# A transformer layer on one core: the output projection in fp16 parts, an earlier negated k, and three projected tiles moved ahead

## The chip, the cores and the metric

The kernel runs on one core of a Trainium2 chip. The core has a matrix engine (TensorE, PE in the rows, with its weight loads as PEld), a vector engine (VectorE, DVE), a scalar engine for functions (ScalarE, ACT), a general engine (GpSimd, POOL) and a queue that issues every DMA of this kernel (SyncE, SP). The engines run side by side and wait for each other by semaphores. The metric is the device time of one execution in microseconds.

## The reference

```python
xn = layernorm(x)                       # x: 4 sequences x 2048 tokens x 256
q, k, v = split(xn @ w_qkv.T)           # 16 heads of 16
q, k = rope(q), rope(k)
o = softmax(q @ k.T / 4) @ v            # for each of the 4 x 16 heads
h = silu(xn @ wg.T) * (xn @ wu.T)       # 768 wide, integer weights / 127
out = x + o @ w_out.T + h @ wd.T
```

All of it is fp32. The kernel splits a number into an fp16 part and an fp16 remainder where it wants fp16 matmuls: a product is then the sum of three products of parts (high x high, high x low, low x high).

## The kernel before

**Preparation (up to about 45 us).** The weights are loaded, scaled by powers of two, split into fp16 parts and turned by TensorE. `w_out` alone is only turned: ScalarE copies it from PSUM in fp32 into `woT` (line 809). VectorE does the scaling and the splits in a chain (lines 1147 to 1239), the last of it `split_lo` (line 1239); then it makes the statistics of block 1 (`row_stats`, `ln_mean`), from which GpSimd computes a scale (`ln_scale`, lines 963 to 992).

**First stage, 16 blocks of 512 tokens (to about 473 us).** Each block makes q, k and v, rotates q and k, writes their fp16 parts to DRAM (`qk_dram`), computes the feed-forward part and stores x plus it as `y_dram`. At its end VectorE splits the last sixth of h (line 1303, both inputs in SBUF), TensorE runs 48 matmuls (line 646) of which the last 18 need that split, VectorE adds x (line 1280), and SP stores the block.

**Second stage, 64 heads of 16 tiles, in steps `c` (one step for one tile).** In step `c` TensorE computes the scores of tile `c` for the row maxima (`max_half`, line 714, two halves of 1024), the scores of the tile 19 steps back for the exponentials (line 785), and the product with v of the tile 21 steps back (`weigh_v`, line 749). VectorE takes the maxima (line 1355). ScalarE takes the exponentials (line 948).

The maxima have to be known before the exponentials of a head begin. GpSimd turns them into three fp16 rows (`split_max`), TensorE turns those (line 775, in step 16h+17), ScalarE copies them, and SP moves them into `q_op` (`load_stab`, line 453). TensorE waits for that DMA at step 16h+19.

In head 0 there is nothing to do beside the maxima, so from tile `DIFF_FROM = 3` on another way is taken: TensorE computes for each half the difference of two score banks, by a matmul with k (line 762) and one with negated k (line 763, `k_neg`); ScalarE takes its positive part (line 934) into `over`, of which there are two; VectorE adds one bank and takes the maximum in one instruction (line 1352). `k_neg` is made by GpSimd at the start of the second stage (line 1099), behind a memset that waits for the last store of `y_dram` (line 1057). ScalarE waits for the same store ahead of its first work of the second stage (line 898).

A finished head is saved by ScalarE from PSUM (`acc_sb`, line 918), its sums go through DRAM, GpSimd multiplies by their inverse (`divide`, line 1095), and SP places it as 16 rows of `oT` (`place_output`, line 461).

**Projection.** `project(q)` (line 685) multiplies 128 tokens of `oT` with `woT`, in fp32, two matmuls of 256 columns. Tiles 48 to 63 belong to the last sequence and need the last head's output. Tiles 0 to 25 are projected in steps 1025 to 1050, one at the end of each, the others behind the steps. Step 1027 is where TensorE waits for the last head's three rows. The last product with v is in step 1044. VectorE adds `y` for two tiles at a time (`add_y`, line 1325).

**The order of SP's queue near the end** is written out (lines 491 to 512): place head 61, load eight blocks of y (`load_y`), move the last head's three rows (`load_stab`), place head 62, store four blocks of the output with three more loads, place head 63, and then store blocks 4 to 15, with the loads of y blocks 11 to 15 between. A load into a buffer waits until the store out of it is done (line 483). Each block is 512 KB.

Of the kernel before, what the change touches and what calls it, by code (L numbers as in the profile page):

```python
# [28 lines left out]
P = 128  # L29
# [46 lines left out]
def layer_program(nc, x, w_qkv, w_out, w_gate, w_up, w_down, cos_tab, sin_tab, ident_in, out, y_dram, qk_dram, inv_dram):  # L76
# [20 lines left out]
    def sem(name):  # L97
        return keep.enter_context(nc.semaphore(name))
# [16 lines left out]
    v_space = sb(keep, "v_space", [P, max(NT * D, (3 * D * D + D * D + 5 * HID * D + (3 * D + 2 * HID) * D) // P)])  # L115
    v_all = v_space[:, 0:NT * D].rearrange("p (t h d) -> p t h d", h=H, d=DH)
    woT = sb(keep, "woT", [P, KT, D])
    exp_scale = sb(keep, "exp_scale", [P, 2])

# [34 lines left out]
    down_max = sb(sa, "down_max", [P, 3, 1])  # L154
    pow_m = sb(sa, "pow_m", [P, 3])
    inv_m = sb(sa, "inv_m", [P, 3])
    scale_m = sb(sa, "scale_m", [P, 3])
# [25 lines left out]
    for nm, rows, cols in (("qkv", 3 * D, D), ("o", D, D), ("d", D, HID), ("gi", HID, D), ("ui", HID, D), ("di", D, HID),  # L183
                           ("dT", HID, D)):
# [9 lines left out]
    wdT32 = nat["dT"]  # L194
    sa.close()
# [9 lines left out]
    over = sb(sB, "over", [P, 2, BANK])  # L205
    sums = sb(sB, "sums", [P, TILES])
# [3 lines left out]
    oT_first = sb(sB, "oT_first", [P, KT, TILES * P])  # L210
# [78 lines left out]
    inv_spread = sem("inv_spread")  # L289
    o_ready = sem("o_ready")  # L290
# [71 lines left out]
    MAT_MAX_READY, H_INV_READY, SCALES_READY, DOWN_SPLIT, LO_MAX_READY = 5, 13, 20, 29, 31  # L362
# [18 lines left out]
    def _(sp):  # L381
# [79 lines left out]
        def place_output(h):  # L461
# [53 lines left out]
    def _(pe):  # L515
# [38 lines left out]
        pe.wait_ge(down_ready, 1)  # L554
        spread_max(down_max[:, 0, 0:1], 2).then_inc(max_full, 1)
# [162 lines left out]
        def step(c):  # L718
# [76 lines left out]
        for q in range(STEPS_B - N1 - 1, NBLK * BLK):  # L795
            project(q)
# [3 lines left out]
    def _(act):  # L800
# [8 lines left out]
        nc.scalar.activation(woT[:, :, :].rearrange("p k e -> p (k e)"), bank(0), ACT.Copy).then_inc(wd_saved, 1)  # L809
# [146 lines left out]
    def _(pool):  # L956
# [95 lines left out]

        pool.wait_ge(down_full, BLK * NBLK)
# [36 lines left out]
        def divide(h):  # L1090
# [18 lines left out]
    def _(dve):  # L1109
# [86 lines left out]
        step_done(nc.vector.tensor_scalar(fix_m[:, 0:2], pow_m[:, 0:2], 1.0 / (W_SCALE * X_SCALE), None, ALU.mult))  # L1196
# [23 lines left out]
        nc.vector.tensor_reduce(down_max[:, 1, :], bank(7)[:, 2 * P:3 * P], AX.X, ALU.max).then_inc(mat_reduced, 1)  # L1220
# [3 lines left out]
        powers(pow_m[:, 2:3], inv_m[:, 2:3], down_max[:, 2, :])  # L1224
        wait_prep()
        step_done(nc.vector.tensor_scalar(scale_m[:, 2:3], inv_m[:, 2:3], W_SCALE, None, ALU.mult))
# [11 lines left out]
        for n in range(2, NSPLIT):  # L1238
            split_lo(n)

        def rope(k, t):
# [15 lines left out]
            for s in range(2):  # L1257
# [3 lines left out]
            nc.vector.tensor_scalar(v_all[:, bass.ds(tile, 1), :, :].rearrange("p a h d -> p (a h d)"), bank(b, D), fix_m[:, 1:2],  # L1261
                                    None, ALU.mult).then_inc(pair_used, 1)
# [145 lines left out]
```

## Time and profile before

| what | time |
|---|---|
| median of 3 runs | 2939.09 us (2939.03 to 2942.41) |
| the profiled execution | 2940.6 us |
| its span, first to last instruction | 2938.8 us |
| TensorE busy | 2871.5 us (98%) |
| VectorE busy | 2671.8 us (91%) |
| ScalarE busy | 2478.5 us (84%) |
| GpSimd busy | 523.0 us (18%) |
| mean granted TensorE clock | 0.989 |

The busy share of TensorE counts matmuls with modelled ends; it is no measure of how fast it could be. The granted clock is a share of 2.4 GHz: 0.50 is the lower level, 1.2 GHz. The 1.8 us between the span and the execution's time lie around the program.

### The profile page before, as it was taken

The numbers are of one execution on the slowest core, as the hardware profiler recorded it, in microseconds if no ns is written. First come the engines' busy times: TensorE is split into PE (matmuls) and PEld (weight loads), VectorE is DVE, ScalarE is ACT, GpSimd is POOL, SyncE is SP. The second block draws the span as 40 slices with busy tenths as digits, with TensorE's granted clock in tenths as the row PEclk, the third lists the DMA queues.
The fourth block names the chain that finished last, engine by engine and source line by source line (L and its number), as shares of the span: only waits on it lengthen the run. The fifth ranks groups of instructions, "written<-read, shape, count | busy, mean of one in ns | idle before, by whom it ended". The sixth has DMA issues, their size and how long they took to land.

```text
span 2938.8 us, 67492 instructions
## 1 busy us (share of the span) xinstructions
PE 2871.5 (98%) x27448; PEld 1062.6 (36%) x27448; DVE 2671.8 (91%) x2938; ACT 2478.5 (84%) x4635; POOL 523.0 (18%) x1086
## 2 busy tenths in 40 slices
PE   6999998999999999999999999999999999999999
PEld 4656664233333333333333333333333333333336
DVE  7667667999999999999999999999999999999952
ACT  4544554999999999999999999999999999999972
POOL 4666673000000000000000000000000000000000
PEclk9999997999999999999999999999999999999999
DMA  3233331011111111111111111111111111111125
GB/s 116 89 92 116 100 94 54 25 32 31 31 31 31 31 31 31 31 31 31 31 31 31 31 31 31 31 31 31 31 31 31 31 31 31 31 31 31 31 64 179
DMA packets 124601, 137.14 MB, mean 47 GB/s; under 512 B 43264, under 2 KB 103296, under 8 KB 124288
## 3 DMA queue, kind: packets, MB, share of 16 engines
q1 hardware_dynamic: 124288, 132.79, 16.6%
q8 instruction: 218, 3.57, 0.5%
q14 instruction: 95, 0.78, 0.1%
HBM read 88.15 MB, written 34.08 MB: 42 GB/s over the span
## 4 chain that ended last, share of the span: by engine, by line
PE 88%; ACT 5%; DVE 4%; issue 2%; DMA 1%; POOL 0%; SPq 0%; DVEq 0%; ACTq 0%; POOLq 0%
PE psum L749 37%; PE psum L714 21%; PE psum L785 17%; PE psum L623 5%; PE psum L594 4%; ACT probs L948 3%; PE psum L696 2%; ACT acc_sb L918 1%; DVE row_max L1355 1%; PE psum L638 1%; ACT hT L842 1%; DVE stats L1114 1%; DVE xnT L1138 1%; DVE h L1271 0%; ACT silu L855 0%
## 5 line engine op out<-in xcount | busy, mean ns | idle before, releaser
L1355 DVE TENSOR_REDUCE row_max<-psum 128x1 f32<-128x1024 f32 x2022 | 2303.0, 1211 | 27.8 <-PE psum L714 27.0
L948 ACT ACTIVATE probs<-psum 128x512 f32<-128x512 f32 x4096 | 2179.1, 595 | 164.3 <-PE psum L785 61.9
L749 PE MATMUL psum<-probs,v_op 128*32 128x256 f32 x15872 | 1297.3, 399 | 0.0
L785 PE MATMUL psum<-q_op,k_op 51*128 51x512 f16 x4096 | 854.9, 381 | 19.1 <-ACT probs L948 15.6
L714 PE MATMUL psum<-k_op,q_op 48*128 48x512 f16 x4070 | 808.2, 389 | 7.2 <-DVE row_max L1355 4.7
L714 PEld LDWEIGHTS psum<-k_op,q_op 48*128 48x128 f16 x4070 | 196.7, 93 | 855.3 <-DVE row_max L1355 537.1
L749 PEld LDWEIGHTS psum<-probs,v_op 128*32 128x32 f32 x15872 | 312.5, 108 | 524.2 <-issue 485.5
L785 PEld LDWEIGHTS psum<-q_op,k_op 51*128 51x128 f16 x4096 | 365.0, 94 | 257.4 <-ACT probs L948 68.0
L1095 POOL TENSOR_TENSOR acc_sb<-acc_sb,inv_rows 128x512 f32<-128x512 f32 x64 | 81.7, 1276 | 1686.7 <-DMA inv_rows<-inv_dram 1686.7
L623 PE MATMUL psum<-xnT,wf 128*128 128x512 f16 x768 | 179.0, 379 | 0.6 <-DVE v_space L1261 0.6
L849 ACT ACTIVATE parts<-qk_rot 128x512 f16<-128x512 f32 x64 | 40.1, 627 | 149.1 <-POOL qk_rot L1018 149.1
L1271 DVE SCALAR_TENSOR_TENSOR h<-psum,h_fix,silu 128x512 f32<-128x512 f32 x96 | 71.9, 749 | 95.7 <-ACT silu L855 95.3
L594 PE MATMUL psum<-wq,xnT 128*128 128x512 f16 (+1 forms) x768 | 129.0, 328 | 9.3 <-DVE y_blk L1280 8.0
L1065 POOL TENSOR_TENSOR ahead<-row_max 128x16 f32<-128x16 f32 x64 | 13.8, 215 | 485.8 <-DVE row_max L1355 460.6
L1030 POOL TENSOR_TENSOR hT<-h,hT 128x512 f16<-128x512 f32 x80 | 94.0, 1183 | 27.3 <-ACT hT L842 27.3
L623 PEld LDWEIGHTS psum<-xnT,wf 128*128 128x128 f16 x768 | 72.3, 98 | 73.2 <-DVE v_space L1261 1.1
L1331 DVE TENSOR_TENSOR y_in<-psum,y_in 128x512 f32<-128x512 f32 x32 | 22.1, 692 | 82.8 <-PE psum L696 82.8
L594 PEld LDWEIGHTS psum<-wq,xnT 128*128 128x128 f16 x768 | 74.5, 98 | 63.4 <-issue 13.2
L855 ACT ACTIVATE silu<-psum,gate_fix 128x512 f32<-128x512 f32 x96 | 66.4, 692 | 34.6 <-PE psum L623 34.6
L646 PE MATMUL psum<-wdT,hT 128*128 128x256 f16 x768 | 86.5, 273 | 0.5 <-POOL hT L1030 0.5
L1018 POOL TENSOR_TENSOR qk_rot<-rot_c,rot_s 128x512 f32<-128x512 f32 x64 | 80.5, 1267 | 13.2 <-DVE rot_s L1258 8.6
L646 PEld LDWEIGHTS psum<-wdT,hT 128*128 128x128 f16 x768 | 75.1, 98 | 9.5 <-issue 1.0
(115 smaller groups left out, 1104.1 us busy)
## 6 DMA issues: line engine op xcount, KB each, us to landing
qk_dram<-staged SPq DMA_DIRECT2D x64, 256.0 KB, 4.9
q_op<-qk_dram SPq DMA_DIRECT2D x128, 128.0 KB
k_op<-qk_dram SPq DMA_DIRECT2D x128, 128.0 KB
x_ln<-in_x SPq DMA_DIRECT2D x16, 512.0 KB, 4.4
x_res<-in_x SPq DMA_DIRECT2D x16, 512.0 KB, 5.3
y_dram<-y_blk SPq DMA_DIRECT2D x16, 512.0 KB, 3.3
k_op<-qk_dram SPq DMA_DIRECT2D x128, 64.0 KB
q_op<-qk_dram SPq DMA_DIRECT2D x128, 64.0 KB
```

Source lines behind the costliest of these rows:

```text
L594: mm = pe.matmul(dst, xnT[:, xp, c, t * P:(t + 1) * P], wqkvT[:, wp, c, e0:e1], start=(c == 0 and n == 0), stop=(c == KT - 1 and n == 2))
L623: mm = pe.matmul(bank(dst), w[:, wp, c, j * P:(j + 1) * P], xnT[:, xp, c, :], start=(c == 0 and n == 0), stop=(c == KT - 1 and n == len(ff ...
L646: mm = pe.matmul(bank(DOWN_BANK[t], D), hT[:, hp, j, t * P:(t + 1) * P], wdT[:, wp, j, :], start=(j == 0 and n == 0), stop=(j == HT - 1 an ...
L714: mm = pe.matmul(bank(2 * half + j), q_op[r:r + ROWS, s, t * P:(t + 1) * P], k_op[r:r + ROWS, s, cols:cols + BANK], start=True, stop=True)
L749: mm = pe.matmul(bank(7)[32 * j:32 * j + 32, n0:n1], v_op[:, h % 2, t, :], probs[:, g3 % PROBS, j * BANK + n0:j * BANK + n1], start=(t == ...
L785: pe.matmul(bank(b), k_op[r:e, h % SLOTS, t * P:(t + 1) * P], q_op[r:e, h % SLOTS, j * BANK:(j + 1) * BANK], start=True, stop=True).then_i ...
L948: nc.scalar.activation(probs[:, g2 % PROBS, j * BANK:(j + 1) * BANK], bank(b), ACT.Exp, scale=to_score).then_inc(s2_used, 1)
L1018: nc.gpsimd.tensor_tensor(qk_rot[:, t % 2, :], rot_c[:, t % 2, :], rot_s[:, t % 2, :], ALU.add).then_inc(qk_ready, 1)
L1030: nc.gpsimd.tensor_tensor(hT[:, 1, j, :], h32[:, j % H_BUFS, :], hT[:, 0, j, :], ALU.subtract).then_inc(hlo_ready, 1)
L1095: nc.gpsimd.tensor_tensor(acc_sb[:, u, :], acc_sb[:, u, :], inv_rows[:, :], ALU.mult).then_inc(o_ready, 1)
L1271: nc.vector.scalar_tensor_tensor(h32[:, j % H_BUFS, :], bank(PAIR_BANK[BLK + j] + 1), h_fix[:, j:j + 1], silu[:, j % 2, :], ALU.mult, ALU. ...
L1355: nc.vector.tensor_reduce(row_max[:, hl % 2, t, half:half + 1], psum[:, 2 * half * BANK:(2 * half + 2) * BANK], AX.X, ALU.max).then_inc(s1 ...
```

## The change

- The projection uses fp16 parts of o and of `w_out`: six matmuls of 256 columns for a tile in place of two in fp32. For that VectorE takes the largest element of `w_out`, scales and splits it in the preparation, and multiplies by `out_fix` when it adds y; v gets a constant scale; GpSimd splits each head's output in two further instructions, into `o_parts`, one buffer, and SP places both parts.
- `k_neg` is made at the end of the first stage. `DIFF_FROM` is 1: the differences begin with the second tile.
- `FILL = 3`: step 1026 projects four tiles in place of one, so that every later step projects a tile that lies three further on.

TensorE at the last head's three rows (steps 1025 and 1026), before; `stab` are the three rows, `probs,v_op` the product with v, `q_op,k_op` the scores, `woT` the projection:

```order
L775 MATMUL psum<-identh,stab 128x128
L785 MATMUL psum<-q_op,k_op 128x512 x2
L749 MATMUL psum<-probs,v_op 32x256 x4
L696 MATMUL psum<-woT,oT_first 128x256 x2
L785 MATMUL psum<-q_op,k_op 128x512 x2
L749 MATMUL psum<-probs,v_op 32x256 x4
L785 MATMUL psum<-q_op,k_op 128x512 x2
L749 MATMUL psum<-probs,v_op 32x256 x4
L696 MATMUL psum<-woT,oT_first 128x256 x2
```

and of the changed kernel at the same place:

```order
L790 MATMUL psum<-identh,stab 128x128
L800 MATMUL psum<-q_op,k_op 128x512 x2
L764 MATMUL psum<-probs,v_op 32x256 x4
L710 MATMUL psum<-woT,oT_first 128x256 x6
L800 MATMUL psum<-q_op,k_op 128x512 x2
L764 MATMUL psum<-probs,v_op 32x256 x4
L800 MATMUL psum<-q_op,k_op 128x512 x2
L764 MATMUL psum<-probs,v_op 32x256 x4
L710 MATMUL psum<-woT,oT_first 128x256 x24
```

The projection of a step has six matmuls, and four tiles stand at the end of step 1026, ahead of the wait in step 1027.

GpSimd between the stages, before, from the last splits of h to the first head's maxima (`ahead`):

```order
L1030 TENSOR_TENSOR hT<-h,hT 128x512 x4
L1057 MEMSET inv_rows 128x512
L1099 TENSOR_SCALAR k_neg<-k_op 128x1024
L1088 COPY v_op<-v_space 128x16x16
L1065 TENSOR_TENSOR ahead<-row_max 128x16
```

and of the changed kernel:

```order
L1048 TENSOR_TENSOR hT<-h,hT 128x512 x4
L1073 TENSOR_SCALAR k_neg<-k_op 128x1024
L1080 MEMSET inv_rows 128x512
L1111 COPY v_op<-v_space 128x16x16
L1088 TENSOR_TENSOR ahead<-row_max 128x16
```

`k_neg` has moved ahead of the memset, and so ahead of the wait for the last store of `y_dram`; it now follows the last split of h at once.

TensorE at the start of the second stage, before (`k_neg` marks the differences):

```order
L646 MATMUL psum<-wdT,hT 128x256 x72
L676 UNCONDITIONAL_BRANCH
L714 MATMUL psum<-k_op,q_op 128x512 x10
L762 MATMUL psum<-k_op,q_op 128x512
L763 MATMUL psum<-k_neg,q_op 128x512
L762 MATMUL psum<-k_op,q_op 128x512
L763 MATMUL psum<-k_neg,q_op 128x512
```

and of the changed kernel:

```order
L658 MATMUL psum<-wdT,hT 128x256 x72
L688 UNCONDITIONAL_BRANCH
L729 MATMUL psum<-k_op,q_op 128x512 x2
L777 MATMUL psum<-k_op,q_op 128x512
L778 MATMUL psum<-k_neg,q_op 128x512
L777 MATMUL psum<-k_op,q_op 128x512
L778 MATMUL psum<-k_neg,q_op 128x512
```

Four matmuls of differences now stand between the two halves of tile 0, and whole scores of two tiles have gone.

The diff, cut to its core:

```diff
-DIFF_FROM = 3
+DIFF_FROM = 1
+FILL = 3
+V_SCALE = 2.0 ** 6
...
+    o_parts = sb(sB, "o_parts", [P, 2, BANK], F16)
+    oT_first = sb(sB, "oT_first", [P, 2, KT, TILES * P], F16)
...
-                sp.dma_start(oT_of(n)[row:row + DH, m * DH // P, j * BANK:(j + 1) * BANK],
-                             acc_sb[32 * j:32 * j + DH, u, :]).then_inc(o_placed, 16)
+                sp.dma_start(oT_of(n)[row:row + DH, :, m * DH // P, j * BANK:(j + 1) * BANK],
+                             o_parts[32 * j:32 * j + DH, :, :]).then_inc(o_placed, 16)
...
             for c in range(KT):
-                mm = pe.matmul(psum[:, 2 * (k % 2) * BANK + t * D:2 * (k % 2) * BANK + (t + 1) * D],
-                               oT_of(k // BLK)[:, c, tok * P:(tok + 1) * P], woT[:, c, :], start=(c == 0), stop=(c == KT - 1))
+                for n, (op, wp) in enumerate(PRODUCTS):
+                    mm = pe.matmul(psum[:, 2 * (k % 2) * BANK + t * D:2 * (k % 2) * BANK + (t + 1) * D],
+                                   oT_of(k // BLK)[:, op, c, tok * P:(tok + 1) * P], woT[:, wp, c, :],
+                                   start=(c == 0 and n == 0), stop=(c == KT - 1 and n == len(PRODUCTS) - 1))
...
             if c > N1:
-                project(c - N1 - 1)
+                done = 0 if c == N1 + 1 else c - N1 - 1 + (FILL if c > N1 + 2 else 0)
+                for q in range(done, c - N1 + (FILL if c >= N1 + 2 else 0)):
+                    project(q)
...
+        pool.wait_ge(pair_full, PAIRS * (NBLK - 1) + BLK)
+        pool.wait_ge(qk_loaded[0], 16 * QK_LOADS)
+        nc.gpsimd.tensor_scalar(k_neg[:, :, :], ...).then_inc(neg_ready, 1)
...
-            nc.gpsimd.tensor_tensor(acc_sb[:, u, :], acc_sb[:, u, :], inv_rows[:, :], ALU.mult).then_inc(o_ready, 1)
+            nc.gpsimd.tensor_tensor(acc_sb[:, u, :], acc_sb[:, u, :], inv_rows[:, :], ALU.mult).then_inc(o_step, 1)
+            pool.wait_ge(o_step, 2 * h + 1)
+            if h >= 1:
+                pool.wait_ge(o_placed, 64 * h)
+            nc.gpsimd.tensor_copy(o_parts[:, 0, :], acc_sb[:, u, :]).then_inc(o_step, 1)
+            pool.wait_ge(o_step, 2 * h + 2)
+            nc.gpsimd.tensor_tensor(o_parts[:, 1, :], acc_sb[:, u, :], o_parts[:, 0, :], ALU.subtract).then_inc(o_ready, 1)
...
+        dve.wait_ge(wd_saved, 1)
+        nc.vector.tensor_reduce(down_max[:, 0, 1:2], woT32, AX.XY, ALU.max, apply_absolute_value=True).then_inc(down_ready, 1)
...
         for n in range(2, NSPLIT):
             split_lo(n)
+        wait_prep()
+        step_done(nc.vector.tensor_tensor(out_fix[:, :], fix_m[:, 1:2], pow_m[:, 3:4], ALU.mult))
+        step_done(nc.vector.tensor_scalar(woT[:, 0], woT32, scale_m[:, 3:4], None, ALU.mult))
+        wait_prep()
+        step_done(nc.vector.scalar_tensor_tensor(woT[:, 1], woT32, scale_m[:, 3:4], woT[:, 0], ALU.mult, ALU.subtract))
+        wait_prep()
...
-            nc.vector.tensor_tensor(y_in[:, b, 2 * u:2 * u + 2, :], bank(2 * (k % 2) + u).rearrange("p (t d) -> p t d", t=2),
-                                    y_in[:, b, 2 * u:2 * u + 2, :], ALU.add).then_inc(res_ready, 1)
+            nc.vector.scalar_tensor_tensor(y_in[:, b, 2 * u:2 * u + 2, :],
+                                           bank(2 * (k % 2) + u).rearrange("p (t d) -> p t d", t=2), out_fix[:, :],
+                                           y_in[:, b, 2 * u:2 * u + 2, :], ALU.mult, ALU.add).then_inc(res_ready, 1)
```

## Rows read from the trace of the kernel before

**Rows 1.** Page, part 4: the chain that ended last, by line.

```profile
PE psum L749 37%; PE psum L714 21%; PE psum L785 17%; PE psum L623 5%; PE psum L594 4%; ACT probs L948 3%; PE psum L696 2%; ACT acc_sb L918 1%; DVE row_max L1355 1%; PE psum L638 1%; ACT hT L842 1%; DVE stats L1114 1%; DVE xnT L1138 1%; DVE h L1271 0%; ACT silu L855 0%
```

**Rows 2.** Chain of waits, last 140 us: start, length (us), engine, line, count.

```profile
2834.28 6.62 DMA q_op<-stabT
...
2844.11 2.01 PE psum L696 x4
...
2885.32 1.06 PE psum L696 x4
...
2895.61 39.06 PE psum L696 x180
```

**Rows 3.** Timeline, last heads: start, us, engine, line, out<-in, count, idle before.

```profile
2825.10 8.28 SPq L484 DMA_DIRECT2D y_in<-y_dram  x8
...
2833.42 1.62 SPq L459 DMA_DIRECT2D q_op<-stabT  x2
...
2895.68 0.60 ACT L918 ACTIVATE acc_sb<-psum 128x512 f32<-128x512 f32 x1 [3.73 <-PE psum L749]
...
2909.44 0.58 SPq L488 DMA_DIRECT2D out_y<-y_in  x1
...
2923.95 0.36 SPq L484 DMA_DIRECT2D y_in<-y_dram  x1
```

**Rows 4.** Windows, last 40 us: us, busy of each engine, clock, DMA share, GB/s.

```profile
2910.00:2920.00 10.00, 10.00 (x48) 8.81 (x47) 4.15 (x6) 0.00 (x0) 0.00 (x0) 1.00 0.97 298
...
2930.00:2939.00 9.00, 4.66 (x22) 3.77 (x20) 2.35 (x4) 0.00 (x0) 0.00 (x0) 1.00 0.89 313
```

**Rows 5.** Timeline, preparation.

```profile
14.23 1.46 POOL L998 CAST v_space<-v_space 128x1536 f32<-128x1536 int32 x1 [2.92 <-DMA v_space<-in_w_down]
...
28.80 1.02 DVE L1229 TENSOR_SCALAR wdT<-v_space,scale_m 128x1536 f16<-128x1536 f32 x1
29.86 1.82 DVE L1231 SCALAR_TENSOR_TENSOR wdT<-v_space,scale_m,wdT 128x1536 f16<-128x1536 f32 x1
```

**Rows 6.** Chain of waits, first 110 us.

```profile
40.13 1.20 issue
```

**Rows 7.** Timeline, from the first stage to the end of head 0.

```profile
466.82 5.40 PE L646 MATMUL psum<-wdT,hT 128*128 128x256 f16 x48 [0.50 <-POOL hT L1030]
466.92 1.15 POOL L1030 TENSOR_TENSOR hT<-h,hT 128x512 f16<-128x512 f32 x1 [0.25 <-ACT hT L842]
...
468.91 0.69 DVE L1303 TENSOR_TENSOR hT<-h,hT 128x512 f16<-128x512 f32 x1 [0.70 <-ACT hT L842]
...
474.51 5.75 DVE L1355 TENSOR_REDUCE row_max<-psum 128x1 f32<-128x1024 f32 x5 [1.77 <-PE psum L714]
...
476.30 0.52 POOL L1057 MEMSET inv_rows<- 128x512 f32 x1 [8.23 <-DMA y_dram<-y_blk]
...
476.99 2.79 POOL L1099 TENSOR_SCALAR k_neg<-k_op 128x1024 f16<-128x1024 f16 x1 [0.16 <-POOL inv_rows L1057]
...
483.32 0.68 DVE L1352 CUSTOM_DVE_ANT_0 over<-psum,over 128x512 f32<-128x512 f32 x1
...
503.71 0.68 DVE L1352 CUSTOM_DVE_ANT_0 over<-psum,over 128x512 f32<-128x512 f32 x1
```

**Rows 8.** Line 1131, first stage: shortest, median, longest ns.

```profile
L1131 DVE TENSOR_SCALAR xn<-x_ln,mv,rs x64: 401/408/1257, 11.3 to 438.1; 128x256 f32<-128x256 f32 x64
```

**Rows 9.** Windows: clock (third from the end) in head 0 and at step 1027.

```profile
474.00:475.00 1.00, 0.61 (x4) 0.12 (x4) 0.49 (x1) 0.00 (x0) 0.00 (x0) 0.95 1.01 347
...
523.00:524.00 1.00, 1.00 (x16) 0.36 (x12) 0.90 (x2) 0.91 (x2) 0.00 (x0) 1.00 0.11 45
...
2840.00:2842.00 2.00, 1.06 (x10) 0.31 (x10) 0.00 (x0) 0.35 (x1) 0.00 (x0) 0.58 0.02 5
```

**Rows 10.** Timeline, maxima of head 63; the multiplication of line 1095 runs from 2821.32 on.

```profile
2807.36 9.13 DVE L1355 TENSOR_REDUCE row_max<-psum 128x1 f32<-128x1024 f32 x8
...
2816.57 13.59 DVE L1355 TENSOR_REDUCE row_max<-psum 128x1 f32<-128x1024 f32 x12
```

More of the change, by code:

```diff
@@ L113, in layer_program @@
     identh = sb(keep, "identh", [P, P], F16)
-    v_space = sb(keep, "v_space", [P, max(NT * D, (3 * D * D + D * D + 5 * HID * D + (3 * D + 2 * HID) * D) // P)])
+    v_space = sb(keep, "v_space", [P, max(NT * D, (3 * D * D + 2 * D * D + 5 * HID * D + (3 * D + 2 * HID) * D) // P)])
     v_all = v_space[:, 0:NT * D].rearrange("p (t h d) -> p t h d", h=H, d=DH)
-    woT = sb(keep, "woT", [P, KT, D])
+    woT = sb(keep, "woT", [P, 2, KT, D], F16)
     exp_scale = sb(keep, "exp_scale", [P, 2])
+    out_fix = sb(keep, "out_fix", [P, 1])
     q_op = sb(keep, "q_op", [P, SLOTS, TILES * P], F16)
@@ L153, in layer_program @@
     mat_max = sb(sa, "mat_max", [P, 3, 2])
[L154 to L157, printed above, removed]
+    down_max = sb(sa, "down_max", [P, 3, 2])
+    pow_m = sb(sa, "pow_m", [P, 4])
+    inv_m = sb(sa, "inv_m", [P, 4])
+    scale_m = sb(sa, "scale_m", [P, 4])
     fix_m = sb(sa, "fix_m", [P, 3])
@@ L194, in layer_program @@
     wdT32 = nat["dT"]
+    woT32 = nat["oT"]
     sa.close()
     sB = ExitStack()
+    k_neg = sb(sB, "k_neg", [P, 2, BANK], F16)
+    over = sb(sB, "over", [P, 2, BANK])
     probs = sb(sB, "probs", [P, PROBS, TILES * P])
     acc_sb = sb(sB, "acc_sb", [P, 2, BANK])
-    k_neg = sb(sB, "k_neg", [P, 2, BANK], F16)
-    over = sb(sB, "over", [P, 2, BANK])
     sums = sb(sB, "sums", [P, TILES])
@@ L216, in oT_of @@
         if n == 0:
-            return oT_first[:, :, :]
-        return v_space[:, (n - 1) * TILES * D:n * TILES * D].rearrange("p (k n) -> p k n", k=KT)
+            return oT_first[:, :, :, :]
+        return v_space[:, (n - 1) * TILES * D:n * TILES * D].bitcast(F16).rearrange("p (a k n) -> p a k n", a=2, k=KT)
     psum = keep.enter_context(nc.psum_tensor("psum", [P, 8 * BANK], F32))
@@ L289, in layer_program @@
     inv_spread = sem("inv_spread")
+    o_step = sem("o_step")
     o_ready = sem("o_ready")
@@ L553, in _ @@
         mm.then_inc(max_full, 1)
-        pe.wait_ge(down_ready, 1)
-        spread_max(down_max[:, 0, 0:1], 2).then_inc(max_full, 1)
+        pe.wait_ge(down_ready, 2)
+        for a in range(2):
+            mm = spread_max(down_max[:, 0, a:a + 1], 2 + a)
+        mm.then_inc(max_full, 1)
         def turn_weights(grp, b):
@@ L689, in project @@
                 pe.wait_ge(s1_used, 2 * N1)
+                pe.wait_ge(prep, OUT_SPLIT)
             if t == 0:
@@ L789, in step @@
             if c > N1:
-                project(c - N1 - 1)
+                done = 0 if c == N1 + 1 else c - N1 - 1 + (FILL if c > N1 + 2 else 0)
+                for q in range(done, c - N1 + (FILL if c >= N1 + 2 else 0)):
+                    project(q)
         run_steps(step)
-        for q in range(STEPS_B - N1 - 1, NBLK * BLK):
+        for q in range(STEPS_B - N1 - 1 + FILL, NBLK * BLK):
             project(q)
@@ L1050, in _ @@
             block_a(k)
+        pool.wait_ge(pair_full, PAIRS * (NBLK - 1) + BLK)
+        pool.wait_ge(qk_loaded[0], 16 * QK_LOADS)
+        nc.gpsimd.tensor_scalar(k_neg[:, :, :], k_op[:, 0, :].rearrange("p (a b n) -> p a b n", a=2, b=2)[:, :, 0, :], -1.0, None,
+                                ALU.mult).then_inc(neg_ready, 1)
         pool.wait_ge(down_full, BLK * NBLK)
@@ L1219, in _ @@
         dve.wait_ge(max_full, 2)
-        nc.vector.tensor_reduce(down_max[:, 1, :], bank(7)[:, 2 * P:3 * P], AX.X, ALU.max).then_inc(mat_reduced, 1)
+        nc.vector.tensor_reduce(down_max[:, 1, :], bank(7)[:, 2 * P:4 * P].rearrange("p (a n) -> p a n", a=2), AX.X,
+                                ALU.max).then_inc(mat_reduced, 1)
         dve.wait_ge(mat_reduced, 2)
@@ L1223, in _ @@
         wait_prep()
[L1224 removed]
+        powers(pow_m[:, 2:4], inv_m[:, 2:4], down_max[:, 2, :])
         wait_prep()
[L1226 removed]
+        step_done(nc.vector.tensor_scalar(scale_m[:, 2:4], inv_m[:, 2:4], W_SCALE, None, ALU.mult))
         step_done(nc.vector.tensor_scalar(fix_m[:, 2:3], pow_m[:, 2:3], QUANT_SCALE / W_SCALE, None, ALU.mult))
@@ L1260, in rope @@
             ins.then_inc(rope_ready, 1)
-            nc.vector.tensor_scalar(v_all[:, bass.ds(tile, 1), :, :].rearrange("p a h d -> p (a h d)"), bank(b, D), fix_m[:, 1:2],
-                                    None, ALU.mult).then_inc(pair_used, 1)
+            nc.vector.tensor_scalar(v_all[:, bass.ds(tile, 1), :, :].rearrange("p a h d -> p (a h d)"), bank(b, D),
+                                    V_SCALE / (W_SCALE * X_SCALE), None, ALU.mult).then_inc(pair_used, 1)
         def gate_up(k, j):
```

15 lines of the change are left out of this document (5 added, 10 removed).

## The prediction

> **What bounds the kernel now.** I read the page's chain first: TensorE with lines 749, 714 and 785 holds three quarters of the path, and the projection, line 696, 2% [rows 1]. The steps of the 64 heads are untouched but for GpSimd, so the change can act in four places only: the preparation, the start of head 0, the wait at step 1027, and what follows it. For each I read the timeline and then the chain of waits. The reader is to see in them that the last 140 us have two bounds one behind the other. Up to the last product with v, at 2895.68 [rows 3], TensorE has no pause longer than the wait at step 1027, and each step has its projection on the path [rows 2]. Behind it the chain still names TensorE for 39.06 us [rows 2], but SP's queue and the windows tell of a second bound of the same length: SP begins with the stores of blocks 4 to 15 only at 2909.44, behind the last head's placing, issues the last load of y at 2923.95 [rows 3], and the DMA engines are 0.97 and 0.89 busy [rows 4]. Twelve stores and five loads of 512 KB are 8.9 MB, at 298 GB/s [rows 4] 29.9 us; from 2909.44 to the end of the span, 2938.8, are 29.4.
>
> **The change part by part**, against the profiled execution (2940.6 us, span 2938.8; the median of the runs is 1.5 lower).
>
> *Preparation.* VectorE gets a scaling and a split of 512 columns behind its last weight split: a third of 1.02 and of 1.82 [rows 5], 0.34 and 0.61, with a tiny product of about 0.15 and three waits of some 0.05: 1.25 us. Then come the statistics for which GpSimd's scale waits. There the chain has 1.20 us of "issue" [rows 6]: GpSimd was not ready when VectorE was. If it still becomes ready at the same moment, some 0.2 is left; if that time follows VectorE, all 1.25. I take +0.2 (0 to 1.3), since "issue" means that nothing in the profile was waited for. The maximum of `w_out` fits into an idle stretch before line 1210.
>
> *Head 0.* Before, the first difference reaches VectorE at 483.32 with tile 3, tile 15 at 503.71 [rows 7]: 1.70 us a tile. Before it lie reductions of 1.15 each (5.75 for 5) and a wait for `k_neg`, which began at 476.99 and took 2.79 [rows 7]. Changed, the two halves of tile 0 end near 476.8 (474.51 + 2 x 1.15). ScalarE's first positive part cannot come before the last store of y has landed, 476.30 by GpSimd's memset [rows 7]; so the first difference reaches VectorE near 477.4, and tile 15 follows 14 x 1.70 later, at 501.2: 2.5 us less. I take -2.3, as four matmuls now stand ahead of tile 0's second half (bounds -3.0 and -1.2, the latter if ScalarE starts a microsecond later).
>
> *The moved k_neg.* It runs on GpSimd from 468.07 (466.92 + 1.15) to 470.86. At 468.91 VectorE wants to split the last h, two SBUF inputs, 0.69 us [rows 7]. The trace before has no such instruction beside GpSimd; the nearest row is line 1131, 0.40 alone and up to 1.26 when it meets GpSimd [rows 8]: held until GpSimd is through. If the split is held so, it ends at 471.6. TensorE needs it after 30 of its 48 matmuls, at 466.82 + 30 x 0.1125 = 470.2 [rows 7], so everything behind is 1.45 later. Bounds 0 and +1.5; I take +1.45, by that row.
>
> *The wait at step 1027.* GpSimd's two new instructions lengthen each head's chain by a cast (a third of 1.46 [rows 5], 0.49), a subtraction (1.15 [rows 7]) and two waits of about 0.1: 1.85. In 62 heads there is room. Not with head 61: its placing stands in SP's queue ahead of eight loads of y, issued from 2825.10 over 8.28 us, and the last head's three rows follow at once at 2833.42 [rows 3] and land at 2840.90, behind the 4 MB [rows 2]. All of it moves by 1.85. The projected tiles do not shorten this wait; they fill it, and leave work out behind step 1044, where it is not the bound. I take +1.85 (0 to 2.5, the cast priced like the subtraction).
>
> *The half clock there.* The clock falls in this wait before [rows 9]. TensorE's idle time now begins about 1.3 us later (five tiles of some 0.69 for two of 1.06) and ends 1.85 later, so it is half a microsecond longer, and I let the clock fall again. The projection of step 1027 took 2.01 [rows 2]; six matmuls at twice 0.1125 and an entry of 0.1 take 1.45: -0.6 (bounds -2.6, if the clock stays up, by an estimate of 2 us from that step's doubled pieces, and +0.3).
>
> *Steps 1028 to 1044.* The projection takes 1.06 of a step [rows 2] but 39.06 / 45 tiles = 0.87 in a row, so 0.19 is entering and leaving. Six fp16 matmuls take 6 x 0.1125 = 0.675, by line 646 with the same shape [rows 7]; with half of the 0.19 it is 0.77, 0.29 less. Fifteen of them lie ahead of the last product with v at full clock: -4.4 (-2.9 with all of the 0.19, -5.8 with none).
>
> *Behind the last product with v.* The placing of the last head ends 1.85 later, by GpSimd; the stores, the loads between them and the last load move with it. After that load eight transfers are left, 4.2 MB, 14.1 us at 298 GB/s, which from 2923.95 is the end of before. So TensorE's 0.19 a tile here buys nothing, and the tail is longer. TensorE let the DMA engines run less than full in the last 9 us, 0.89 to 0.97 [rows 4], 0.7 us, and that goes. I take +1.2 (-0.8 to +1.9).
>
> Sum: 0.2 - 2.3 + 1.45 + 1.85 - 0.6 - 4.4 + 1.2 = **-2.6**: 2938.0 for a profiled execution, 2936.5 beside the median.
>
> **Rivals.**
>
> *TensorE alone bounds the tail.* For it: the chain of waits [rows 2]. Then after the save of the last head come 13.8 (to 2909.44) and 1.85 for the placing, 16 tiles of 0.675, 10.8, and, as before, 4.1 from the end of TensorE's run (2934.67) to that of the span: 30.5 in place of 43.1, without the time in which the placing lands. The last term is then -12.6, the sum -16.4, 2922.7. Against it: the 8.9 MB do not fit into what is left behind 2909.44 + 1.85, and loads wait for stores.
>
> *The clock stays up in head 0.* It began to fall at 474 to 475, after some 2 us without a matmul (472.22 to the first scores, just ahead of 474.51), and is at full again at 523 [rows 7, 9]. With differences from the start the first microseconds are denser. At full clock VectorE would bound a tile, 2 x 0.68 [rows 7], and 14 x (1.70 - 1.36) = 4.8 us more go: 2931.7. Against it: the pause ahead stays.
>
> *GpSimd holds VectorE's reductions (slower).* 1.64 us more of GpSimd a head lie beside the reductions, which set the step. If they were held as line 1131 was [rows 8], 62 heads x 1.64 = 102 us, 3038; from 0.1 us a head on (6 us) it decides. Against it: eight reductions took 9.13, 1.14 each, and twelve with GpSimd's multiplication among them 13.59, 1.13 [rows 10].
>
> The Trainium skill (SBUF — State Buffer, "Who interferes with whom") has it that a VectorE instruction with two SBUF inputs waits for the whole of a GpSimd instruction that reads SBUF, and that a reduction on trn2 never does. By that rule the last split of h is held, as taken above from another instruction's row, without it the sum would be -4.0; and this third rival falls, with which the two rows of reductions agree.
>
> **Numbers.** A measurement of this kernel can tell about 0.2% from no change, 5.9 us. My forecast has 0.75, the tail on TensorE 0.06, the clock 0.13, the held reductions 0.06. Faster by over 0.2% (below 2933.2): 0.06, with 0.10 of the clock's and 0.14 of the forecast's own spread, which reaches there if steps save 0.39 and the wait or the split costs nothing: 0.30. Slower (above 2945): 0.06 and 0.01 of the forecast: 0.07. Same: 0.63. All lower ends together would give -12, all upper ones +3.4; I take 2930 to 2941.5, which holds most of the forecast and of the clock's case.
>
> **What would show it.** Right: GpSimd's scale of block 1 starts within 0.3 us of 41.34; the last split of h ends 2 us later; tile 15's difference 2.3 us earlier against tile 0's first reduction; the last head's rows land 1.85 later after head 63's last reduction; steps 0.29 us shorter; from the save of the last head to the end 44 us and not 31. Wrong: a step as long as before (ScalarE's ring of banks sets it; the sum is then +1.8), a clock at full in head 0, or a last store that waits for TensorE.

## The result, and the profile after

The changed kernel takes 2932.58 us (median of 13 runs, 2931.43 to 2935.97), the kernel before 2939.03 in the same comparison: a ratio of 0.9979, with a 95% interval from 0.9972 to 0.9987. That is 6.45 us less, just beyond the 5.9 us that the prediction took as the least that can be told from no change. The forecast was 2936.5, its range 2930 to 2941.5.

The profiled execution took 2935.97 us and is the slowest of the 13, 3.4 above their median; its span is 2934.2, 4.6 less than before. So some lengths below are longer than in a typical execution. The span can be cut at five instructions that both kernels have, so that each term of the forecast stands beside a measured length (us):

| stretch | before | after | difference | forecast |
|---|---|---|---|---|
| start to VectorE's first reduction of scores | 474.51 | 475.04 | +0.53 | +0.2 and +1.45 |
| to GpSimd's `ahead` of head 0 | 30.84 | 28.64 | -2.20 | -2.3 |
| to GpSimd's `ahead` of head 63 | 2324.89 | 2321.32 | -3.57 | 0 |
| to the next matmul of scores behind the wait in step 1027 | 10.70 | 13.75 | +3.05 | +1.85 |
| to ScalarE's save of the last head | 54.74 | 49.93 | -4.81 | -0.6 and -4.4 |
| to the end of the span | 43.12 | 45.52 | +2.40 | +1.2 |

Line numbers have moved: 714, 749, 785 and 696 of before are 729, 764, 800 and 710 of the changed kernel. Its page, the busy shares and then the chain by line [rows 1]:

```profile
PE 2854.9 (97%) x27582; PEld 1052.0 (36%) x27582; DVE 2667.8 (91%) x2946; ACT 2480.9 (85%) x4639; POOL 636.2 (22%) x1214
...
PE psum L764 37%; PE psum L729 21%; PE psum L800 17%; PE psum L635 5%; PE psum L606 4%; ACT probs L966 3%; ACT acc_sb L936 1%; DVE row_max L1390 1%; PE psum L650 1%; ACT hT L860 1%; DVE stats L1139 1%; PE psum L710 0%; DVE xnT L1163 0%; DVE h L1305 0%; DMA out_y<-y_in 0%
```

The projection (line 696, now 710) went from 2% of the chain to less than half a percent, and stores of the output are in it: the tail of the program no longer hangs on TensorE.

The preparation and the change of stages, from the timeline of the changed kernel (start, us, engine, line, out<-in, count, idle before and what ended it):

```profile
38.56 0.15 DVE L1269 TENSOR_TENSOR out_fix<-fix_m,pow_m 128x1 f32<-128x1 f32 x1
38.63 0.49 DVE L1270 TENSOR_SCALAR woT<-v_space,scale_m 128x512 f16<-128x512 f32 x1
39.15 0.75 DVE L1272 SCALAR_TENSOR_TENSOR woT<-v_space,scale_m,woT 128x512 f16<-128x512 f32 x1
...
41.86 0.26 POOL L995 TENSOR_SCALAR ve<-mv 128x4 f32<-128x4 f32 x1 [7.33 <-DVE mv L1148]
...
468.71 2.78 POOL L1073 TENSOR_SCALAR k_neg<-k_op 128x1024 f16<-128x1024 f16 x1
...
469.56 0.72 DVE L1337 TENSOR_TENSOR hT<-h,hT 128x512 f16<-128x512 f32 x1 [0.69 <-ACT hT L860]
...
475.04 2.36 DVE L1390 TENSOR_REDUCE row_max<-psum 128x1 f32<-128x1024 f32 x2 [1.65 <-PE psum L729]
...
477.48 1.08 ACT L952 ACTIVATE over<-psum 128x512 f32<-128x512 f32 x2 [7.95 <-PE psum L778]
...
478.23 0.69 DVE L1387 CUSTOM_DVE_ANT_0 over<-psum,over 128x512 f32<-128x512 f32 x1 [0.83 <-ACT over L952]
...
502.04 0.69 DVE L1387 CUSTOM_DVE_ANT_0 over<-psum,over 128x512 f32<-128x512 f32 x1
```

The three new instructions of VectorE are 1.4 us long, and GpSimd's scale of block 1 starts at 41.86, 0.5 later than before, now released by VectorE: part of the 1.20 us of "issue" [rows 6] was cover, the rest was not. The last split of h lies wholly beside the negation and takes 0.72, against 0.69 alone [rows 7]; it was not held. The difference of tile 15's first half comes 27.00 after the first reduction, against 29.20 [rows 7].

The wait at step 1027. First SP's queue and the filled-in tiles (timeline), then pieces of the chain of waits (start, us, what), then the windows (length, busy of PE, PEld, DVE, ACT, POOL, clock, DMA share, GB/s):

```profile
2819.34 3.33 SPq L487 DMA_DIRECT2D v_space<-o_parts  x4
...
2822.72 8.40 SPq L494 DMA_DIRECT2D y_in<-y_dram  x8
...
2831.16 2.24 SPq L469 DMA_DIRECT2D q_op<-stabT  x2
...
2831.37 2.79 PE L710 MATMUL psum<-woT,oT_first 128*128 128x256 f16 x24
...
2832.64 6.07 DMA q_op<-stabT
...
2841.93 1.39 PE psum L710 x6
...
2845.75 0.76 PE psum L710 x6
...
2834.00:2838.00 4.00, 0.17 (x2) 0.00 (x0) 0.30 (x1) 0.00 (x0) 0.00 (x0) 1.00 0.71 225
2838.00:2842.00 4.00, 3.25 (x21) 0.74 (x22) 0.00 (x0) 2.14 (x4) 0.00 (x0) 0.52 0.00 1
```

The queue has the order of before [rows 3], with everything later against head 63's last reduction: by GpSimd's two instructions, and because the four DMAs of the placing, each row now in two pieces of 1 KB, took 3.33 us to issue. Before, the same four were issued in 2.43:

```profile
2822.62 2.43 SPq L477 DMA_DIRECT2D v_space<-acc_sb  x4
```

In the changed kernel TensorE is through with the filled-in tiles at 2834.16, goes on at 2838.75, behind the transfer of the rows, and then has the lower of its two clocks, 1.2 GHz. A tile of the projection takes 1.39 there and 0.76 from the next step on, against 1.06 [rows 2].

The tail, by SP's queue, one add of VectorE and three windows:

```profile
2902.25 2.59 SPq L487 DMA_DIRECT2D v_space<-o_parts  x4
2904.89 0.58 SPq L498 DMA_DIRECT2D out_y<-y_in  x1
...
2919.65 0.36 SPq L494 DMA_DIRECT2D y_in<-y_dram  x1
2920.05 8.12 SPq L498 DMA_DIRECT2D out_y<-y_in  x7
...
2910.70 1.41 DVE L1365 SCALAR_TENSOR_TENSOR y_in<-psum,out_fix,y_in 128x512 f32<-128x512 f32 x2 [6.78 <-DMA y_in<-y_dram]
...
2893.00:2903.00 10.00, 10.00 (x94) 8.96 (x93) 6.64 (x10) 0.00 (x0) 3.04 (x3) 1.00 0.06 16
2908.00:2918.00 10.00, 6.62 (x58) 5.25 (x56) 2.82 (x4) 0.00 (x0) 0.00 (x0) 1.00 1.02 330
2923.00:2928.00 5.00, 0.00 (x0) 0.00 (x0) 1.41 (x2) 0.00 (x0) 0.00 (x0) 0.89 1.09 385
```

From 2893 to 2903 TensorE is full and the DMA engines move 16 GB/s, as SP's queue stands at the placing; then they are full, and VectorE's adds, and TensorE behind them, wait for loads of y. The last load is 31.0 behind the save of the last head (2888.68), before 28.3 [rows 3].

### The profile page after: what moved, and what is told of

It reads as the page before. It is cut to its first block, busy times and chain, and to the rows that moved or that the text cites. A ratio compares the mean times of both kernels' runs of the same rounds, so it can differ in the third digit from the quotient of the medians.

```text
span 2934.2 us, 67972 instructions
## 1 busy us (share of the span) xinstructions
PE 2854.9 (97%) x27582; PEld 1052.0 (36%) x27582; DVE 2667.8 (91%) x2946; ACT 2480.9 (85%) x4639; POOL 636.2 (22%) x1214
## 4 chain that ended last, share of the span: by engine, by line
PE 86%; ACT 5%; DVE 4%; issue 2%; DMA 1%; POOL 0%; SPq 0%; POOLq 0%; DVEq 0%; ACTq 0%
PE psum L764 37%; PE psum L729 21%; PE psum L800 17%; PE psum L635 5%; PE psum L606 4%; ACT probs L966 3%; ACT acc_sb L936 1%; DVE row_max L1390 1%; PE psum L650 1%; ACT hT L860 1%; DVE stats L1139 1%; PE psum L710 0%; DVE xnT L1163 0%; DVE h L1305 0%; DMA out_y<-y_in 0%
## 5 line engine op out<-in xcount | busy, mean ns | idle before, releaser
L800 PE MATMUL psum<-q_op,k_op 51*128 51x512 f16 x4096 | 854.4, 381 | 20.7 <-ACT probs L966 15.6
L1088 POOL TENSOR_TENSOR ahead<-row_max 128x16 f32<-128x16 f32 x64 | 13.8, 215 | 365.4 <-DVE row_max L1390 339.6
L1365 DVE SCALAR_TENSOR_TENSOR y_in<-psum,out_fix,y_in 128x512 f32<-128x512 f32 x32 | 23.3, 746 | 74.9 <-PE psum L710 60.2
```

The costliest lines, as they stand in the source:

```text
L800: pe.matmul(bank(b), k_op[r:e, h % SLOTS, t * P:(t + 1) * P], q_op[r:e, h % SLOTS, j * BANK:(j + 1) * BANK], start=True, stop=True).then_i ...
```

## Experiments

Times are medians. In the comparisons of this section the kernel before had 2939.4; the changed kernel's 2932.58 stood beside 2939.03.

**The two halves of the change.** First the projection alone: the changed kernel with

```
-DIFF_FROM = 1
+DIFF_FROM = 3
-FILL = 3
+FILL = 0
```

and the negation back behind the memset.

> Only the projection by fp16 parts of o and w_out: the differences begin with the fourth tile as before, the negated k is made in its old place behind the memset, and no tiles are projected ahead in the last head's wait. Theory: from the landmarks of the two traces, +0.5 in the preparation, 0 in head 0, +3.0 in the wait for the last head's three rows, -4.8 in the steps of the projection, +2.4 behind the last save: +1.1, so 2940 us against 2939. If the 3.6 us that heads 0 to 63 lost in the trace of the changed kernel belong to this part, 2936.5. Rival: the projected tiles in the wait were needed for the gain in the steps; then 2942 or more.

Measured 2935.46, ratio 0.9987 [0.9978, 0.9996]: near the second of the theory's two numbers. Heads 0 to 63 took 2320.57 us, so the gain there came with this half. The wait at step 1027 lasted 12.19 from `ahead`.

Then the other half, on the kernel before: `DIFF_FROM = 1`, and the negation ahead of GpSimd's wait for the last down projection; `k_neg` and `over` lie ahead of `probs` in SBUF, as in the changed kernel.

> The kernel before with nothing but the negated k made in the first stage and the differences from the second tile. Theory: head 0 alone gains, -2.2 us from the first reduction to GpSimd's 'ahead' of head 0 (28.64 against 30.84), and the last split of h is not held (0.72 us beside the negation): 2936.8 against 2939.0. If the 3.6 us over heads 0 to 63 belong to this part, 2933.2. Rival, as in the prediction: the split is held by the negation, the first reduction comes 1.45 later than in the kernel before, and 2938.3 is left.

Measured 2937.15, 0.9989 [0.9980, 0.9998]; head 0 took 28.68, the split 0.73, the heads 2323.09. The median alone would not decide, since the rival's 2938.3 lies within its interval; the trace does: the first reduction comes at 474.15, before at 474.51, so the rival falls, and with it the hold. The halves add up: -4.0 and -2.3 are -6.3, beside -6.45 for the whole.

**The tiles that fill the wait**, the changed kernel with `FILL = 0`:

> The changed kernel without the three tiles projected ahead (one tile a step from step 1025 on). Theory: the tiles lie in a wait that the last head's rows end, and behind the last save it is the DMA engines and SP's queue that set the end: same time as the changed kernel within 1 us, 2932.6. Rival: TensorE bounds the end, and three tiles of 0.76 come back: 2934.9.

Measured 2933.22, 0.9979 [0.9970, 0.9988]: no difference that can be told, though the interval takes in the rival's 2934.9 too. Against the rival speak the traces: TensorE's last matmul ends at 2918.15 of a span of 2931.4 here, and at 2922.00 of 2934.2 in the changed kernel, in both over 12 us ahead of the end. The tiles put work into a wait, and take it out of a tail that TensorE does not bound.

**The wait at step 1027.** In SP's loop the eight loads go behind the last head's rows:

```
             load_stab(h)
+            if h == HEADS - 1:
+                for k in range(Y_BUFS):
+                    load_y(k)
...
-            if h == HEADS - 2:
-                for k in range(Y_BUFS):
-                    load_y(k)
```

> The changed kernel with the eight loads of y issued behind the last head's three rows instead of ahead of them. Theory: what TensorE waits for at step 1027 is SP's queue (eight issues of 1.05 us) and then the 4 MB ahead of the rows; with the rows first they land near 2832.5 instead of 2838.75, TensorE goes on when its tiles end at 2834.2, 4.6 earlier, and the clock no longer falls there, 1.7 less in step 1027: -6.3, 2926.3. Rival: the adds of y then wait for the loads that come later, TensorE waits for them in its turn, and the gain is under 2 us.

Measured 2927.90, 0.9959 [0.9945, 0.9972]. Its timeline (SP's queue and the matmul that waited before) and windows:

```profile
2827.87 1.58 SPq L469 DMA_DIRECT2D q_op<-stabT  x2
...
2829.50 8.37 SPq L494 DMA_DIRECT2D y_in<-y_dram  x8
...
2833.92 0.39 PE L800 MATMUL psum<-q_op,k_op 51*128 51x512 f16 x2
...
2834.00:2838.00 4.00, 4.00 (x36) 1.27 (x36) 1.63 (x3) 2.86 (x6) 0.00 (x0) 1.00 1.09 350
2838.00:2842.00 4.00, 4.00 (x38) 1.79 (x34) 0.00 (x0) 3.82 (x8) 0.00 (x0) 1.00 1.09 348
```

The wait is gone and the clock stays at 2.4 GHz, while the same 4 MB travel. From head 63's `ahead` to the save it takes 56.52 in place of 63.68. It was the order in SP's queue. The medians moved by 4.7, less than the 6.3 expected, which had been worked out from one trace of the changed kernel with one of the longer waits (13.75; 12.14 to 13.98 in the traces with that order).

**The tail.** Blocks of y are stored and loaded in the gaps of the last placing:

```
-        STORED_EARLY = 4
+        STORED_EARLY = 5
...
+        store_and_load(range(STORED_EARLY))
+        place_output(HEADS - 1, lambda: store_and_load([5]), lambda: store_and_load([6, 7]))
+        store_and_load(range(8, NBLK))
```

Here `store_and_load` stores a block and issues the load that its buffer allows, and the two functions are called behind the DMAs of the sums and of the spread rows.

> The changed kernel with another order in SP's queue behind the last steps: five blocks of y stored ahead of the last head's placing instead of four, a sixth between its sums and its reciprocals, two more while its rows of reciprocals travel, each with the load that its buffer allows. Theory: behind the last save the end is set by SP's queue and the DMA engines, which are nearly idle (0.02 to 0.10) for 16 us and then full; moved into that gap, three to four transfers of 1.7 us leave the end, and TensorE bounds it by 16 tiles behind the landing of the placing: 45.5 us from the last save to the end become 36 to 39, 2924 to 2927. Rival: the four small transfers of the placing wait behind the blocks of y in the DMA engines, the placing ends later by as much, and the gain is under 3 us.

Measured 2925.92, 0.9952 [0.9939, 0.9966]; 38.8 from the save to the end, as forecast. But the rival's mechanism is there too, smaller than its price. SP's queue (the store of the reciprocals, and the first DMA that waits for its landing) and TensorE's last tiles:

```profile
2891.90 0.78 SPq L480 DMA_DIRECT2D inv_dram<-inv_sum  x1
2896.53 1.71 SPq L483 DMA_DIRECT2D inv_rows<-inv_dram  x4
...
2908.37 13.52 PE L713 MATMUL psum<-woT,v_space 128*128 128x256 f16 x96 [3.98 <-DMA v_space<-o_parts]
```

The store of 8 KB landed 4.6 us after its issue, behind 1 MB of y. The Trainium skill (DMA: Bandwidth & Descriptors, "Queues, rings and completion order") says that the descriptors of a ring are consumed in its order; this row and the rows of step 1027 agree. TensorE then waited 3.98 for the placing.

Both orders together:

> The changed kernel with both orders: the last head's rows ahead of the eight loads, and the blocks of y stored in the gaps of the last placing. Theory: the two waits are apart, so the gains add: 4.7 and 6 to 9 from 2932.6, 2919 to 2922. Rival: what is won ahead of the last save only lets the transfers begin earlier, and the loads, now later, hold the adds: no better than the better of the two.

Measured 2920.03, 0.9935 [0.9921, 0.9948]: the gains add. Then the same with no block between the sums and the reciprocals:

```
-        place_output(HEADS - 1, lambda: store_and_load([5]), lambda: store_and_load([6, 7]))
-        store_and_load(range(8, NBLK))
+        place_output(HEADS - 1, lambda: None, lambda: store_and_load([5, 6]))
+        store_and_load(range(7, NBLK))
```

> As the kernel with the rows first and the stores in the gaps, but with no block between the sums and the reciprocals: two stores and two loads lie in the time of the spread rows, the others behind the placing. Theory: in the kernel with a block there, the store of the reciprocals landed 4.6 us after its issue (1.4 in the changed kernel), behind 1 MB, and TensorE waited 3.83 for the placing; without it the placing lands some 2 to 3 us earlier and TensorE bounds the end: 2917 to 2918. Rival: the blocks that are now later make the DMA engines the bound, 2920 as before.

Measured 2918.73, 0.9932 [0.9918, 0.9945], 0.7 above the expected upper end. The intervals of the two kernels overlap, so the 1.3 us between them rest on the traces. TensorE's last tiles in the kernel with a block there:

```profile
2901.23 12.26 PE L713 MATMUL psum<-woT,v_space 128*128 128x256 f16 x96 [3.83 <-DMA v_space<-o_parts]
```

and without it SP's queue, TensorE's last tiles and a window among them:

```profile
2886.51 0.35 SPq L480 DMA_DIRECT2D inv_dram<-inv_sum  x1
...
2887.94 2.33 SPq L483 DMA_DIRECT2D inv_rows<-inv_dram  x4
...
2900.20 10.65 PE L713 MATMUL psum<-woT,v_space 128*128 128x256 f16 x96 [1.21 <-DMA v_space<-o_parts]
...
2902.00:2907.00 5.00, 5.00 (x49) 4.49 (x47) 2.80 (x4) 0.00 (x0) 0.00 (x0) 1.00 1.08 372
```

The reciprocals land after 1.4 us, TensorE waits 1.21, and the same 96 matmuls take 10.65 at full clock where they took 12.26. Now the DMA engines and TensorE are full together, and 35.5 is left behind the save, 37.4 with the block. This version is 13.9 us faster than the changed kernel and 20.7 faster than the kernel before.

**Does GpSimd hold the split?** Beside the negation it did not. The changed kernel with another instruction ahead of the negation:

```
+        pool.wait_ge(hlo_ready, HT * NBLK - 2)
+        nc.gpsimd.tensor_tensor(over[:, :, :], h32[:, 2:4, :], h32[:, 2:4, :], ALU.mult)
```

> The changed kernel with one more GpSimd instruction just ahead of the negation: a product of two fp32 inputs in SBUF, 128x1024, written to a tile that nothing reads before it is overwritten. It lies beside the last split of h on VectorE (two SBUF inputs). Theory: as beside the negation, the split is not held: 0.7 us, first reduction at 475.0. Rival: it was the form of the negation (one fp16 input) that did not hold it; beside this one it takes until GpSimd is through, 1.5 us or more, and the first reduction comes at 476 or later.

One run, 2932.53. Its timeline:

```profile
468.74 1.89 POOL L1072 TENSOR_TENSOR over<-h 128x1024 f32<-128x1024 f32 x1
470.60 3.22 POOL L1075 TENSOR_SCALAR k_neg<-k_op 128x1024 f16<-128x1024 f16 x1
...
469.61 1.57 DVE L1339 TENSOR_TENSOR hT<-h,hT 128x512 f16<-128x512 f32 x1 [0.70 <-ACT hT L860]
```

The rival is right about the split: it ends at 471.18, 0.55 behind the end of the fp32 product (470.63), and the negation, which begins beside it, takes 3.22 and not 2.78. The first reduction comes at 475.76, 0.7 later than in the changed kernel and just short of the rival's 476. So the form of GpSimd's instruction makes the difference. The product has two inputs in SBUF and fp32, the negation one and fp16; which of the two counts, no run separates. The Trainium skill (SBUF — State Buffer, "Who interferes with whom") has it that a VectorE instruction with two SBUF inputs contends with a GpSimd instruction that reads SBUF: it did beside a product of fp32 tiles, and did not beside an fp16 negation that was already running. The measurement decides: the form of the neighbour has to be tried.

**Where heads 0 to 63 gained.** GpSimd has two more instructions in each, and still a head took 36.77 (median) and not 36.84. The projection's factor `out_fix`, 4 bytes a partition, takes a slot of 32 bytes ahead of `q_op`: in the compiled program `q_op` begins at byte 84,928 of a partition and no longer at 84,896, and all tiles behind it move along. Those of the second stage now begin at multiples of 64 bytes, before at 32 beyond one. So the kernel before got one line,

```
+    unused = sb(keep, "unused", [P, 1])
```

> The kernel before with one unused tile of 4 bytes a partition where the changed kernel has its factor for the output, so that all tiles behind it lie at other addresses. The kernels with the projection by parts need 2320.3 to 2321.3 us from head 0's 'ahead' to head 63's, those without 2323.1 and 2324.9. Theory A: it is the addresses, and this one needs 2321. Theory B: it is not, and this one needs 2323 to 2325, most heads 36.8 to 36.9 and not 36.76 to 36.77.

One run gave 2936.30. The same kernel timed:

> The kernel before with one unused tile of 4 bytes a partition, timed. Every tile from q_op on begins at a multiple of 64 bytes, as in the changed kernel, and no longer 32 beyond one, as in the kernel before. Theory: 3.3 us from head 0's 'ahead' to head 63's, as in its first look: 2936.1 against 2939.4, and 2321.6 us over the heads. Rival: the first look was chance, 2939 and 2323 to 2325.

Measured 2936.51, 0.9991 [0.9982, 1.0000]. The reverse, the same line added behind `out_fix` in the changed kernel:

> The changed kernel with one more unused tile of 4 bytes (a slot of 32) behind the factor for the output, so that the tiles again begin 32 bytes beyond a multiple of 64, as in the kernel before. Theory: the 3.6 us that heads 0 to 63 gained come from the addresses alone and are lost again: 2323 to 2325 over the heads, 2936 in all. Rival: the projection by parts gains there by itself, 2321 and 2932.6.

Measured 2936.07, 0.9989 [0.9980, 0.9998] to the kernel before: of the 6.45 us of the change 3.35 are left, so 3.1 are lost. And a tile `[P, 9]` in the kernel before, which moves everything by 64:

> The kernel before with an unused tile of 36 bytes (two slots of 32), which moves all tiles by 64 bytes and leaves them 32 beyond a multiple of 64. Theory: what counts is where the tiles begin against multiples of 64, so nothing changes: 2939, and 2323 to 2325 over the heads. Rival: any other address does it, 2936 and 2321.

Measured 2938.85, 0.9998 [0.9988, 1.0007]. For the lengths, the timeline's rows of GpSimd's `ahead` in heads 2 and 63, 61 heads apart (the first two heads vary from 74.5 to 76.7 us between all these traces). The kernel before:

```profile
581.52 0.21 POOL L1065 TENSOR_TENSOR ahead<-row_max 128x16 f32<-128x16 f32 x1 [7.26 <-DVE row_max L1355]
...
2830.24 0.21 POOL L1065 TENSOR_TENSOR ahead<-row_max 128x16 f32<-128x16 f32 x1 [7.31 <-DVE row_max L1355]
```

with its tiles moved by 32 bytes:

```profile
580.42 0.21 POOL L1067 TENSOR_TENSOR ahead<-row_max 128x16 f32<-128x16 f32 x1 [7.33 <-DVE row_max L1357]
...
2826.10 0.22 POOL L1067 TENSOR_TENSOR ahead<-row_max 128x16 f32<-128x16 f32 x1 [7.24 <-DVE row_max L1357]
```

with its tiles moved by 64:

```profile
581.22 0.22 POOL L1067 TENSOR_TENSOR ahead<-row_max 128x16 f32<-128x16 f32 x1 [7.30 <-DVE row_max L1357]
...
2829.59 0.21 POOL L1067 TENSOR_TENSOR ahead<-row_max 128x16 f32<-128x16 f32 x1 [7.33 <-DVE row_max L1357]
```

the changed kernel:

```profile
579.29 0.21 POOL L1088 TENSOR_TENSOR ahead<-row_max 128x16 f32<-128x16 f32 x1 [3.50 <-DVE row_max L1390]
...
2825.00 0.21 POOL L1088 TENSOR_TENSOR ahead<-row_max 128x16 f32<-128x16 f32 x1 [5.35 <-DVE row_max L1390]
```

and the changed kernel with its tiles moved back:

```profile
578.10 0.22 POOL L1089 TENSOR_TENSOR ahead<-row_max 128x16 f32<-128x16 f32 x1 [3.94 <-DVE row_max L1391]
...
2825.80 0.21 POOL L1089 TENSOR_TENSOR ahead<-row_max 128x16 f32<-128x16 f32 x1 [5.23 <-DVE row_max L1391]
```

The differences are 2248.72, 2245.68, 2248.37, 2245.71 and 2247.70. Over all traces, the ten from kernels whose tiles begin at multiples of 64 lie between 2245.28 and 2246.03, the four with the 32 bytes between 2247.70 and 2248.72. The intervals of the medians would not settle it (one reaches 1.0000, one overlaps that of the change); that no length of one kind lies among those of the other does. From head 0 to head 63 the four runs of this question took 2321.59, 2321.10, 2322.54 and 2324.54, the third half a microsecond short of its theory's range. About 3 us of the result (1.7 to 3.4 by the 61 heads, 2.9 and 3.1 by the medians) are the addresses, and have nothing to do with what the change computes. Which access pays for the 32 bytes no run tells; all tiles were moved together. The loss is not an even one: with the changed kernel's tiles moved back, 18 of the 61 heads take 0.09 to 0.19 us longer than in the changed kernel, and the others the same within 0.06.

## Why the prediction was right or wrong

*Preparation* (+0.2, bounds 0 to 1.3): +0.5 in the profile; the start of the second stage is at 473.9 to 474.7 in the five traces without the parts and at 474.5 to 475.5 in the eight with them and without an added instruction, 0.8 later in the mean. "Issue" was partly time of VectorE after all, and GpSimd's scale started 0.5 behind 41.34, not within the 0.3 that the prediction named as a sign.

*The moved k_neg* (+1.45): this step failed. The split took 0.72 and ended 0.7 later than before, not 2, as it began 0.65 later. The price came from line 1131 [rows 8], another instruction beside another neighbour, GpSimd's split of h (line 1030), which has two inputs in SBUF; the run with the fp32 product shows that the effect exists for this very split, but not beside the negation. The bound 0 was the right end. (By the prediction's own rows a hold would have cost about 1.36, 471.55 less 470.19, and not 1.45.)

*Head 0* (-2.3): -2.20, and -2.16 with this half alone. The first difference came 3.19 behind the first reduction (478.23), where 2.9 was forecast, and from there tile 15 followed at 1.70 a tile as before: of the 2.5 worked out 2.2 were left, and the 0.2 taken off for this was nearly the right size. The granted clock was 0.50 from 478 to 520 in both kernels, so the case of the clock staying up did not come.

*The wait at step 1027* (+1.85, at most +2.5): +3.05 in the profile. In the six traces with the parts and SP's old order it is 12.14 to 13.98, 13.1 in the mean, and 10.70 to 11.20, 11.0 in the mean, in the five without: +2.1. The mechanism was as forecast; the term left out that the placing's DMAs, in twice as many pieces, take 0.5 to 0.9 longer to issue.

*The clock there* (-0.6) and *steps 1028 to 1044* (-4.4): -4.81 together against -5.0. The clock did fall, though TensorE's pause grew by 1.7 (2.89 to 4.59) and not by half a microsecond. The projection of step 1027 took 0.62 less, and a later projected tile costs 0.30 less in a step; sixteen of them, not fifteen, lie there at full clock. That makes -5.4; where the other 0.6 went stays open.

*Behind the last product with v* (+1.2, at most +1.9): +2.40 in the profile; 45.1 against 43.2 in the means of the traces with SP's old tail (six and five), +1.9. The reason was right, that SP's queue and the DMA engines set the end and TensorE's shorter tiles buy nothing. The term was mis-sized: the first store behind the placing comes 16.2 behind the save, before 13.8 [rows 3], which is 2.45 and not 1.85, and from the last load to the end 0.3 was won back (14.55 against 14.85) and not 0.7.

*The heads between* (0): -3.57, missed altogether. The prediction looked at what instructions were added there, and not at what a new tile does to the addresses of the others. Without it the sum would be close, though with the wait and the tail dearer than forecast: the changed kernel with its tiles moved back is 3.35 us below the kernel before by medians, and the forecast's sum without the failed hold is -4.0.

Of the rivals, TensorE did not bound the tail, and the reductions on VectorE were not held (a head became no longer). The failed step and the missed one both make the kernel faster than forecast: in the profile by 1.1 (+0.53 in place of +1.65) and by 3.6. The wait and the tail, 1.2 dearer each, took about half of that back. So it is in part luck that the time, 3.9 below the forecast, lies inside its range, in the part that had a chance of 0.30; that chance was given for shorter steps or a wait or split that costs nothing, and not for other addresses.

## What to carry to other kernels

When a change adds a tile, however small, look where the tiles behind it begin; a control with nothing but the tile tells an accident of addresses from the effect of the change. Ahead of a change to the engine that is busy longest, ask what stands in the issuing queue ahead of the transfer for which that engine waits: two new orders of SP's queue gave 13.9 us, twice what the change itself gave. And small transfers that someone waits for go ahead of large ones: here a store of 8 KB landed 4.6 us after its issue behind 1 MB, and 1.4 us after it with nothing ahead.

## What the runs showed of the hardware that was not expected

- The beginning of the tiles in SBUF, 0 or 32 bytes against a multiple of 64, is worth 1.7 to 3.4 us in 61 heads here, 0.03 to 0.06 us a head in the mean.
- The split of h on VectorE took 0.72 us beside a GpSimd negation of fp16 and 1.57 beside a GpSimd product of two fp32 tiles, behind whose end it ended by 0.55.
- After a wait of 3.98 us for the placing TensorE's last 96 matmuls took 13.52 us, with a granted clock of 0.50 from 2908 to 2914, and after one of 3.83 us 12.26, at 0.50 from 2902 to 2904 there; after one of 1.21 us they took 10.65, at 1.00 throughout. So some 2.7 us more of waiting cost 1.6 to 2.9 more behind it.
